# Key copies of the first attention moved ahead of a weight remainder and of the weight maxima

## What was changed

On ScalarE the cast of the output weights (`act_split(3)`) moves from ahead of the projections to behind the copies of groups 0 and 2, and group 0 waits for two remainders instead of three. On VectorE the four odd key copies come right after the query weights' remainder (`split(2)`); then come the output weights' remainder, and the maxima of set 0, with the further sets placed between the query copies and after them: set 1 behind group 9, set 2 behind group 11, set 3 behind group 13, and sets 4 to 8 behind group 15. The amount of work is the same.

```diff
@@ scalar
-            act_split(3)
...
+            act.wait_ge(A["wlo"], 2)
+            act_attn0_project(act, 0)
             act.wait_ge(A["wlo"], 3)
-            for g in range(0, 3 * MT0 + 1, 2):
+            act_attn0_project(act, 2)
+            act_split(3)
+            for g in range(4, 3 * MT0 + 1, 2):
                 if g == 2 * MT0:
                     act.wait_ge(A["wlo"], 4)
                 act_attn0_project(act, g)
@@ vector
             split(2)
+            dve.wait_ge(A["wlo"], 3)
+            for g in range(1, 2 * MT0, 2):
+                dve_attn0_project(dve, g)
+            split(3)
             dve_maxima(0)
+            dve.wait_ge(A["wlo"], 4)
+            dve_attn0_project(dve, 2 * MT0 + 1)
             dve_maxima(1)
-            for g in range(1, 3 * MT0, 2):
-                if g == 3:
-                    split(3)
-                dve.wait_ge(A["wlo"], 3 if g == 1 else 4)
-                dve_attn0_project(dve, g)
-                if 3 <= g < 3 * MT0 - 1:
-                    dve_maxima((g + 1) // 2)
+            dve_attn0_project(dve, 2 * MT0 + 3)
+            dve_maxima(2)
             dve_attn0_max(dve, 0, 0)
             dve_attn0_shift(dve, 0, 0)
             dve_attn0_project(dve, 3 * MT0 + 1)
-            dve_maxima(6)
+            dve_maxima(3)
             dve_attn0_project(dve, 3 * MT0 + 3)
-            dve_maxima(7)
-            dve_maxima(8)
+            for n in range(4, B + 1):
+                dve_maxima(n)
             dve_scales()
```

## The program it belongs to

```python
x = x + L0_xattn(layernorm(x), ctx, Wq, Wkv_expand, Wout)    # x: 8 x 100 x 512, ctx: 8 x 361 x 128
x = x + L0_ffn(layernorm(x), Wg, W1, W2, W3)                 # 8 experts, the top 2
x = x + L1_xattn(layernorm(x), ctx, ...)
x = x + L1_ffn(layernorm(x), w_gate_up, w_down)              # weights and activations quantised

def L0_xattn(q, ctx, Wq, Wkv, Wout):                         # 16 heads of 32, causal
    qp = q @ Wq.T
    k, v = split(ctx @ Wkv.T, 2)
    attn = softmax(mask(qh @ kh.T / sqrt(32)))
    return (attn @ vh) @ Wout.T

def quant_dequant(v):                                        # L1_ffn, per row of each weight
    scale = maximum(max(abs(v)) / 127, 1e-8)
    return clip(round(v / scale), -127, 127) * scale
```

## Baseline

| what | before |
|---|---|
| time, median of 3 | 795.77 us |
| the profiled execution, its own time | 800.24 us |
| its span | 798.4 us |
| mean granted TensorE clock | 0.936 |
| PE, DVE, ACT, POOL busy | 85%, 64%, 52%, 31% |
| chain that ended last | PE 53%, issue 15%, DVE 12%, ACT 7% |

### Its profile

How to read it: one execution, slowest core, us unless ns; L and a number is a source line. 1 busy time by engine, 2 the same in 40 slices (tenths; PEclk the granted TensorE clock), 3 DMA queues, 4 the chain that set the end, 5 groups by cost and what they waited for, 6 DMA issues and landing times.

```text
span 798.4 us, 12007 instructions
## 1 busy us (share of the span) xinstructions
PE 676.3 (85%) x4229; PEld 542.2 (68%) x4235; DVE 510.6 (64%) x1041; ACT 416.1 (52%) x779; POOL 249.6 (31%) x276
## 2 busy tenths in 40 slices
PE   0789999861899999999398999999999799799975
PEld 0588777651777777769296888978887387566542
DVE  3886677366565665625768777467775535677684
ACT  2604466444465565533228777468786532455543
POOL 2000642133132222107306747228373001122232
PEclk9988899775899999999599999999999999999997
DMA  8563943398667556569410133222368962111000
GB/s 249 207 231 110 328 122 85 106 387 310 226 204 249 166 170 192 170 223 291 127 31 5 58 83 76 62 49 62 93 195 222 367 229 74 53 54 40 14 14 30
DMA packets 80988, 119.09 MB, mean 149 GB/s; under 512 B 40649, under 2 KB 61053, under 8 KB 77345
## 3 DMA queue, kind: packets, MB, share of 16 engines
q1 hardware_dynamic: 77793, 109.80, 42.8%
q0 software_dynamic: 3136, 8.53, 4.2%
HBM read 97.24 MB, written 27.62 MB: 156 GB/s over the span
## 4 chain that ended last, share of the span: by engine, by line
PE 53%; issue 15%; DVE 12%; ACT 7%; POOL 5%; DMA 5%; ACTq 1%; SPq 0%; DVEq 0%; POOLq 0%
PE PS L148 12%; PE PS L150 11%; PE PS L149 11%; PE PS L1302 3%; PE PS L1363 3%; PE PS L1479 3%; POOL wraw L898 3%; PE PS L1664 3%; ACT w_hi L951 2%; DMA raw<-wkv_in 2%; DMA yg<-ys_scratch,slots 2%; PE PS L1687 1%; PE PS L1346 1%; DVE xt_lo L1720 1%; POOL yg L862 1%
## 5 line engine op out<-in xcount | busy, mean ns | idle before, releaser
L898 POOL TENSOR_TENSOR wraw<-wraw,rinv 128x361 f32<-128x361 f32 (+1 forms) x104 | 80.6, 788 | 104.8 <-DVE rinv L1883 104.0
L1726 DVE TENSOR_TENSOR w_lo<-w,w_hi 128x1408 fp32r<-128x1408 f32 x40 | 64.8, 1621 | 39.4 <-ACT w_hi L951 39.4
L1040 ACT ACTIVATE wraw<-PS,nmx 128x361 f32<-128x361 f32 (+1 forms) x104 | 58.6, 565 | 23.4 <-DVE nmx L1890 20.8
L1890 DVE TENSOR_REDUCE nmx<-PS 128x1 f32<-128x361 f32 (+1 forms) x104 | 54.5, 527 | 22.5 <-PE PS L150 22.0
L926 POOL TENSOR_TENSOR wraw<-gs,us 128x352 f32<-128x352 f32 (+1 forms) x28 | 26.7, 955 | 133.7 <-ACT gs L1217 106.4
L855 POOL DMA_INDIRECT xb<-xn_scratch,rows x20 | 35.0, 1751 | 103.2 <-PE PS L1274 100.1
L1893 DVE TENSOR_TENSOR pt_lo<-PS,pt_hi 128x384 fp32r<-128x384 f32 (+1 forms) x104 | 55.3, 532 | 14.3 <-ACT pt_hi L1046 13.3
L951 ACT CAST w_hi<-w 128x1408 fp32r x40 | 54.7, 1369 | 18.2 <-issue 9.9
L148 PE MATMUL PS<-w_hi,xt_hi 128*128 128x352 f32 x160 | 56.9, 356 | 6.0 <-DVE xt_lo L1720 5.8
L1479 PE MATMUL PS<-ident,wraw 128*128 128x128 f32 x312 | 51.9, 275 | 4.8 <-POOL wraw L898 2.8
L1302 PE MATMUL PS<-w,ht 128*128 128x512 f32 (+1 forms) x120 | 54.9, 593 | 0.6 <-DVE ht L1738 0.6
(11 more groups left out here) (274 smaller groups left out, 1854.8 us busy)
## 6 DMA issues: line engine op xcount, KB each, us to landing
w<-w_in SPq DMA_DIRECT2D x20, 768.0 KB, 5.7
w<-w_in SPq DMA_DIRECT2D x8, 1408.0 KB, 11.3
fq_raw<-foldq_in SPq DMA_DIRECT2D x6, 1088.0 KB, 8.1
cx_raw<-tile_scratch SPq DMA_DIRECT2D x6, 1024.0 KB, 5.1
ys_scratch<-yb SPq DMA_DIRECT2D x20, 256.0 KB, 5.7
ctx_scratch<-ctxo SPq DMA_DIRECT2D x24, 192.0 KB, 1.9
fp_raw<-foldp_in SPq DMA_DIRECT2D x6, 640.0 KB, 5.2
wraw<-wup_in SPq DMA_DIRECT2D x12, 256.0 KB, 4.3
```

The lines of the kernel that those rows point to most:

```text
L898: pool.tensor_tensor(P1[slot][0:rows, 0:NK], P1[slot][0:rows, 0:NK], rinv[0:rows, jj, t:t + 1].broadcast_to((rows, NK)), ALU.mult).then_in ...
L1040: act.activation(P1[weights_slot(m, t)][r, 0:NK], PS[r, scores_bank(m, t), 0:NK], ACT.Exp, bias=nmx[r, jj, t:t + 1], accum_out=rsum[r, jj, ...
L1726: dve.tensor_tensor(WL[which][:, :], w12_of(dve_wlo.e, which), WH[which][:, :].bitcast(F32), ALU.subtract) \
L1890: dve.tensor_reduce(nmx[r, jj, t:t + 1], PS[r, scores_bank(m, t), 0:NK], AX.X, ALU.max, negate=True).then_inc(C["max"], 1)
```

## Expected

The prediction took VectorE's weight maxima as the bound: a 2.1 us wait for sets 6 and 7 puts the last at 72.2 against 70.9, +1.3, taken as +1.0, or 796.8 us; 8 in 10 between 792.5 and 800.5.

## Timing with the edit

Change in run time: +0.58%.

The changed kernel takes 801.25 us (median of 20 runs, 796.33 to 806.32), against 795.69 us (median of 20, 792.30 to 800.92) before. The ratio is 1.0058, 95% interval 1.0039 to 1.0077: some 4.6 us slower.

A forecast was written before the change was run, and what follows sets the result against it.

The forecast's parts named there:

- +1.0: Whole kernel: the slowdown in us that the prediction took, giving 796.8 us.
- early key copies would free TensorE and that this gains nothing: Key copies on VectorE: query products from 38.6 instead of 44.0, last ending at 59 instead of 66.4; nothing leaves VectorE.
- some 10 us: TensorE, done early, ahead of the turn of the scales: the predicted length of its wait.
- VectorE would wait for sets 6 and 7: VectorE after set 5: loads issued only after set 3's maxima land at 66.3, 2.1 us of waiting.
- the +1.3 that its walk gave: VectorE's rows summed to the last weight maximum: 72.2 against 70.9 before, so 1.3 us later.
- the rest follows shifted: Everything behind the turn of the scales: moves by the same delay, with no further cost.
- The clock as the strongest way to the other side: TensorE in the values' products: clock back from half 5 us earlier returns some 3 us, giving 793.5 us; faster by over 1%: 0.05.

## Afterwards

### Why the prediction missed the size and had the late load right

The forecast was 796.8 us, in a range of 792.5 to 800.5, no change within 1%. The measured median is 801.25 us, 0.75 above the top of the range; by the ratio 1.0058 on the 795.77 us that the forecast started from it is 800.4. The direction, slower by under 1%, was right. The size, +1.0, was too small by 3.6.

**The main cause of the loss** has two parts. First, VectorE finishes the last of the 26 weight maxima 1.2 us later. The loads of sets 6 and 7 of the weights (of nine, 0 to 8) are asked for only when the maxima of set 3 are in, and that is now at 57.93 instead of 47.80 us, so VectorE waits 2.24 us for them. Second, TensorE, which needs that maximum to turn (transpose) the scales, waits 10.2 us for it, against 1.6 before. Its clock falls to half in that wait and stays there to 93.2 us, where before it was at half from 72.1 to 82.3 and from 85.7 to 89.1. From the turn of the scales to the first residual sum this takes 21.8 us instead of 18.7, another 3.1. Together that is 4.3 us of the 4.6 measured; how close the two come is partly chance, as the 18.7 is from a single execution of the kernel before, one that took 4.5 us more than the median.

Two edits of the changed kernel bear this out. With the maxima of set 3 alone moved ahead of the first row maxima, so that the loads go out at 52.20, VectorE's wait vanishes, the 21.8 us fall to 19.1 and the ratio to the kernel before falls from 1.0058 to 1.0014; their intervals don't meet, though that of the changed kernel's second measurement, 1.0047 (1.0018 to 1.0075), reaches into the second one. With TensorE's wait alone filled by 48 products whose result is overwritten, the clock holds through the wait and through the next group of products, the 21.8 us fall to 20.6 and the ratio is 1.0023. With both edits (38 products) it is 0.9991.

**That early key copies would free TensorE and that this gains nothing: right.** The forecast had the query products start at 38.6, scores at 50.1 and the last query product ending at 59; measured were 38.5, 50.0 and 59.0. TensorE's earlier finish turned into a wait for the scales, 10.2 us long where "some 10 us" was forecast.

**That VectorE would wait for sets 6 and 7: right.** The sum of VectorE's rows, with 8.4 us from asking to landing, put the landing at 66.3, the wait at 2.1 us and the last maximum at 72.2. Measured: 66.33, 2.24 and 72.10. What made this exact was to carry the load's dependence on earlier maxima along in the walk. The forecast then took +1.0 of the +1.3 that its walk gave, without a reason.

**That "the rest follows shifted": wrong, and this is the step that failed.** It carried the delay at the scales unchanged to the end. The same products behind the scales don't cost the same: 32 products of weights and values take 2.95 us at full clock and 5.46 at half, and the changed kernel ran two such groups at half where the kernel before ran one. The term left out was 3.1 us.

**The clock as the strongest way to the other side: the right term with the wrong sign.** The forecast named it, with some 3 us for its return 5 us earlier. It returned 11 us later instead. The price of a group of products was well read (5.2 against 2.8 us; measured 5.46 against 2.95), though the row given for it has only the 5.2, and 5 us less of half clock are worth 2.5 us at most, not 3. The direction wasn't argued from anything. The forecast put the half clock of the kernel before behind waits, and two of its stretches fit (from 41.3, between waits of 2.51 and 1.46 us, and from 72.1, after one of 1.58); a third, from 85.7, came with no wait. A wait six times as long ahead of a stage at half clock should have made the way to slower at least as likely, and the range lopsided upward.

**What the clock answers to is known in part.** The fall inside the long wait needs no loads: with the maxima of set 3 moved ahead the clock fell near 64.6 us, 2 us after TensorE's last product, while the DMA share was 0.00 from 61 to 65. Nor do loads alone bring it down: in one execution of the kernel before with 8 extra products in its 1.6 us wait it stayed at 1.00 through DMA shares of 1.04 and 1.12. Yet the falls with TensorE at work (at 72.1 and 85.7 before the change, at 75.4 with 48 products) came while the loads ran at a share of 0.8 or more. Why it falls there, and when it comes back, is open. The stages at 0.50 coincide with heavy loads in part only (a share of 0.90 at 85 to 87 after the change, but 0.04 at 79 to 81).

The Trainium skill, "TensorE: Matmul & The Clock Gate", section "Part 1: The HAM clock gate", says that "the default state is throttled, and activity releases the throttle". The fall at 65.9 us, inside the 10.2 us wait, agrees with it, as does the full clock that 48 products kept in the same place. Two things don't follow from it: the stay at half from 72.8 to 93 us, in which TensorE was busy in nearly all of every stage, and the fall near 76.7 where, with 54 products in the wait, TensorE had paused 0.25 us in the 14 us up to 76.58, when it ran out of work. There the measurement decides, and the reason is open.

### What to carry to other kernels

When work is moved ahead on an engine that releases buffers, follow what its displaced work was releasing: here a load stood behind the maxima of set 3, and the date of that load made the last maximum later, with VectorE's work unchanged in amount. An engine that is made to finish early and then wait isn't neutral if it is TensorE: look at its granted clock before and behind the wait, and price the next stage at both levels. The product with the values doesn't read the scales; it waits for them only because their turn stands ahead of it in TensorE's order, and no run here moved it. A date that is 1 us later in the middle can be 4 us later twenty microseconds on.

### What the runs showed of the hardware

- Products whose result is thrown away can make a kernel faster: 48 of 0.18 us each in TensorE's 10.2 us wait kept the granted clock at 1.00 (2.4 GHz) there and cut the next group of products from 5.46 to 2.95 us. The ratio to the kernel before went from 1.0058 to 1.0023, and with 54 of them on another chip from 1.0047 to 1.0004; in each pair the intervals overlap.
- At 0.50 (1.2 GHz) the clock stayed some 20 us with TensorE busy in the changed kernel, in both of its traces (until 93.2 and 92.8), and with 48 products in the wait it stayed for 17 us, from 75.4 to 92.5. With the maxima of set 3 moved ahead, and so the scales turned 2.3 us earlier, it was back near 82. What ends such a stretch was not found.
- In that kernel the clock fell 2 us after TensorE's last product with no load in flight (DMA share 0.00 from 61 to 65 us), and in the kernel before with 8 extra products it stayed at 1.00 at DMA shares of 1.04 and 1.12.
- Eight products in the 1.6 us wait of the kernel before went with an execution of 788.15 us and no fall of the clock from 60 to 96 us, while other runs of the same kernel took up to 803.97 us: a spread of 2% in one kernel, wider than all the differences measured here. Its runs stood at a mean clock of 0.949 to 0.954 (five) or of 0.932 to 0.941 (seven).
